# The half angle as a product with a sigmoid, in a fused tokenizer and transformer kernel

### What does this kernel compute?

```python
q = _l2norm(to_heads(q))
k = _l2norm(to_heads(k))
cos = jnp.einsum('bhsd,bhtd->bhst', q, k)
g_dist = jnp.arccos(jnp.clip(cos, -1.0 + EPS, 1.0 - EPS)) * SPHERE_RADIUS
attn_score = (1.0 + g_dist / BANDWIDTH ** 0.5) ** (-D_INTRINSIC - ALPHA)
n_r = jnp.sum(attn_score, axis=-1)
n_c = jnp.sum(attn_score, axis=-2)
k_tilde = (n_r ** (-A))[..., :, None] * attn_score * (n_c ** (-A))[..., None, :]
probs = k_tilde / jnp.maximum(jnp.sum(k_tilde, axis=-1, keepdims=True), 1e-12)
out = jnp.einsum('bhst,bhtd->bhsd', probs, v)
...
h = h + _L0_attn_ref(_layernorm(h, axis=-1), ...)
h = h + _L0_ffn_ref(_layernorm(h, axis=-1), ...)
```

### What was edited?

With c the clipped cosine, the argument of the arctangent becomes c times sigmoid(-ln(1 - c*c) / 2), which is c / (1 + sqrt(1 - c*c)). GpSimd squares c into one of four slots, ScalarE takes one logarithm of it and the sigmoid, and GpSimd multiplies by c. ScalarE's steps are put in another order, and the first normalisation goes from VectorE to ScalarE. VectorE's two clips of a sequence become one, as do its two key sums of a pair (but for pair 0) and its two value additions. The turnings of a sequence's output come one sequence later, the third output copy goes from ScalarE to VectorE, and all passes are written out.

```diff
-        STEPS_AT = [[], [("logs", 0)], [("logs", 1)],
-                    [("logs", 2), ("set", SIG_ATAN), ("tanh", 0)],
-                    [("atan", 0), ("set", LN_EXP), ("logs", 3)],
-                    [("ln", 0), ("logs", 4)], [("exp", 0), ("logs", 5)], [("logs", 6)]]
-
-        ANGLES_AT = {-1: (1, "tanh"), 1: (2, "tanh"), 3: (3, "tanh"), 5: (1, "atan"), 7: (2, "atan"), 9: (3, "atan")}
-
-        POWERS = [(1, "ln"), (1, "exp"), (2, "ln"), (3, "ln"), (2, "exp"), (3, "exp")]
-        MASS_AT = {0: 1, 1: 2, 3: 3}
+        STEPS_AT = {0: [("logs", 0), ("ln", 2)],
+                    1: [("exp", 2), ("logs", 1)],
+                    2: [("ln", 3)],
+                    3: [("logs", 2), ("exp", 3)],
+                    4: [("logs", 3), ("set", SIG_ATAN), ("half", 0), ("half", 1)],
+                    5: [], 6: [],
+                    7: [("atan", 0), ("set", LN_EXP), ("logs", 4), ("logs", 5)]}
+
+        ANGLES_AT = {-1: (2, "half"), 1: (3, "half"), 3: (1, "atan"), 5: (2, "atan"), 9: (3, "atan")}
+
+        MASS_AT = {0: 1, 2: 2, 4: 3}
+        MASS_U_AT = {5: 0, 6: 1}
+        X1_AT = 6
...
-        MASS_U_AT = {5: 0, 6: 1}
-        OUT_ON_DVE = {0, 1}
+        OUT_ON_DVE = {0, 1, 2}
+        LAST_AT = 3
...
-            every = {-1, 0, 1, 2}
-            body(-2, set(), {2})
-            body(-1, {2}, {1, 2})
-            body(0, {1, 2}, {0, 1, 2})
-            with eng.Fori(1, NG - 2) as it:
-                body(it, every, every)
-            body(NG - 2, every, {-1, 0, 1})
-            body(NG - 1, {-1, 0, 1}, {-1, 0})
-            body(NG, {-1, 0}, {-1})
+            before = set()
+            for it in range(-2, NG + 1):
+                now = {off for off in (-1, 0, 1, 2) if 0 <= it + off < NG}
+                body(it, before, now)
+                before = now
...
-            def difference(g, s):
-
-                pool.wait_ge(ln_ready, g * G + s + 1)
-                pool.tensor_tensor(sc[0:S, s, :], lnp[0:S, s % 2, :], sc[0:S, s, :], ALU.subtract).then_inc(x_ready, 1)
+            def square(g, s):
+
+                pool.wait_ge(clip_ready, g * G + s + 1)
+                if s >= SLOTS:
+                    pool.wait_ge(tan_ready, g * G + s - SLOTS + 1)
+                pool.tensor_tensor(half[0:S, s % SLOTS, :], sc[0:S, s, :], sc[0:S, s, :], ALU.mult).then_inc(square_ready, 1)
+
+            def tangent(g, k):
+
+                pool.wait_ge(half_ready, g * HV + k + 1)
+                for s in (2 * k, 2 * k + 1):
+                    pool.tensor_tensor(sc[0:S, s, :], sc[0:S, s, :], half[0:S, s % SLOTS, :], ALU.mult
+                                       ).then_inc(tan_ready, 1)
...
             def body(it, before, now):
+                out_, score, proj = 0 in now, 1 in now, 2 in now
                 for s in range(G):
-                    if 0 in now and s in MASS_AT:
+                    if score and s in (4, 6):
+                        tangent(it + 1, s // 2 - 2)
+                    if score:
+                        square(it + 1, s)
+                    if out_ and s in MASS_AT:
                         scale_values(it, MASS_AT[s])
-                    if 0 in now and s == 4:
+                    if out_ and s == 6:
                         add_bias(it)
-                    if 1 in now and s:
-                        difference(it + 1, s - 1)
-                if 1 in now:
-                    difference(it + 1, G - 1)
-                for u in range(4 if 2 in now else 0):
+                for u in range(4 if proj else 0):
                     q_heads(it + 2, u)
-
-                if 1 in now:
-                    scale_values(it + 1, 0)
+                for k in range(2, HV) if score else ():
+                    tangent(it + 1, k)
+                    if k == 2:
+                        scale_values(it + 1, 0)
...
-            def logs(it, s):
-
-                act.wait_ge(clip_ready, it * 2 * G + 2 * s + 2)
-                if s >= 2:
-                    act.wait_ge(x_ready, it * G + s - 1)
-                act.activation(lnp[0:S, s % 2, :], sc[0:S, s, :], ACT.Ln, bias=1.0)
-                act.activation(sc[0:S, s, :], sc[0:S, s, :], ACT.Ln, bias=1.0, scale=-1.0).then_inc(ln_ready, 1)
+            def logs(g, s):
+
+                act.wait_ge(square_ready, g * G + s + 1)
+                act.activation(half[0:S, s % SLOTS, :], half[0:S, s % SLOTS, :], ACT.Ln, bias=1.0, scale=-1.0
+                               ).then_inc(ln_ready, 1)
+
+            def normalise1(g):
+
+                act.wait_ge(shift1_ready, g + 1)
+                for t in range(NR):
+                    act.activation(x1[:, t, :], h_in[:, t, :], ACT.Identity, bias=shift1[:, t:t + 1],
+                                   scale=rstd1[:, t:t + 1]).then_inc(x1_ready, 1)
...
-                if step == "tanh":
-                    act.wait_ge(x_ready, g * G + 2 * k + 2)
-                    act.activation(two(k), two(k), ACT.Tanh, scale=0.25).then_inc(tanh_ready, 1)
+                if step == "half":
+                    act.wait_ge(ln_ready, g * G + 2 * k + 2)
+                    at = half[0:S, 2 * k % SLOTS:2 * k % SLOTS + 2, :]
+                    act.activation(at, at, ACT.Sigmoid, scale=-0.5).then_inc(half_ready, 1)
                 else:
-                    act.wait_ge(tanh_ready, g * HV + k + 1)
+                    act.wait_ge(tan_ready, g * G + 2 * k + 2)
                     act.activation(two(k), two(k), ACT.Arctan).then_inc(atan_ready, 1)
...
             def body(it, before, now):
+                out_, score, proj = 0 in now, 1 in now, 2 in now
                 if now == {2}:
                     act.preload_act_table_set(LN_EXP)
                 for s in range(G):
-                    if 0 in now and s not in OUT_ON_DVE:
+                    if out_ and s not in OUT_ON_DVE:
                         weighted_out(it, s)
-                    if s == 2 and 2 in now:
+                    if s == 1 and proj:
                         rstd(rstd1, mv1, mv1_ready, it + 2, rstd1_ready, rstd_order(it, 1))
-                    for step, n in STEPS_AT[s] if 1 in now else ():
-                        if step == "logs":
+                    for step, n in STEPS_AT[s]:
+                        if step == "logs" and score:
                             logs(it + 1, n)
-                        elif step == "set":
+                        elif step == "set" and score:
                             act.preload_act_table_set(n)
-                        elif step in ("tanh", "atan"):
+                        elif step in ("half", "atan") and score:
                             angle(it + 1, n, step)
-                        else:
-                            power(it + 1, n, step)
-                    if 0 in now and s:
-                        out_turned(it, s - 1)
-                if 1 in now:
-                    logs(it + 1, G - 1)
-                if 0 in now:
+                        elif step in ("ln", "exp") and out_:
+                            power(it, n, step)
+                    if s == X1_AT and proj:
+                        normalise1(it + 2)
+                    if out_ and s > 1:
+                        out_turned(it, s - 2)
+                if out_:
+                    out_turned(it, G - 2)
                     out_turned(it, G - 1)
-                    if 2 not in now:
+                if score:
+                    for step in ("ln", "exp"):
+                        power(it + 1, 0, step)
+                    for n in (6, 7):
+                        logs(it + 1, n)
+                if out_:
+                    if not proj:
                         rstd(rstd2, mv2, mv2_ready, it, rstd2_ready, rstd_order(it, 2))
-                for u in range(8 if 2 in now else 0):
+                for u in range(8 if proj else 0):
                     qk_raw(it + 2, u)
-                    if u == RSTD2_AT and 0 in now:
+                    if u == RSTD2_AT and out_:
                         rstd(rstd2, mv2, mv2_ready, it, rstd2_ready, rstd_order(it, 2))
                     if u == 4:
                         qk_norm(it + 2, 0)
-                if 2 in now:
+                if proj:
                     qk_norm(it + 2, 1)
-                if now & {0, 1}:
+                if out_ or score:
                     act.preload_act_table_set(SIG_ATAN)
                 for u in range(-1, UNITS):
-                    if u >= 0 and 0 in now:
+                    if u >= 0 and out_:
                         sigmoid(it, u)
-                    if 1 in now and u in ANGLES_AT:
+                    if score and u in ANGLES_AT:
                         angle(it + 1, *ANGLES_AT[u])
-                if 1 in now:
+                if score:
                     act.preload_act_table_set(LN_EXP)
-                    for k, step in POWERS:
-                        power(it + 1, k, step)
+                    for step in ("ln", "exp"):
+                        power(it + 1, 1, step)
...
-                for i in range(2):
```

(105 more changed lines are left out.)

### Where does the old version spend its time?

The page is one execution under the profiler, slowest core; times in us unless marked ns, Lnnn a source line. Parts: engine busy times, 40 slices in busy tenths (PEclk is TensorE's granted clock), DMA queues, the critical chain, the costliest instruction groups (busy, mean ns, idle before and its releaser), DMA issues.

```text
span 1048.5 us, 18291 instructions
## 1 busy us (share of the span) xinstructions
PE 819.4 (78%) x6962; PEld 663.5 (63%) x6962; DVE 654.4 (62%) x1464; ACT 669.5 (64%) x753; POOL 351.0 (33%) x256
## 2 busy tenths in 40 slices
PE   5979535574488886988897889788978898697797
PEld 4844213363377775776776778676866786586596
DVE  0565653463766787668765777677677678665452
ACT  1212021699987894787778777796789689767120
POOL 3033240462382064205520642164126404600100
PEclk9989665676599998999998999899999999999889
DMA  9730002010001000100110011001100000100000
GB/s 307 257 104 1 0 11 80 13 31 1 1 2 60 1 27 6 56 3 21 37 31 3 27 31 31 3 28 31 32 2 27 31 1 1 56 2 1 27 1 26
DMA packets 23311, 36.93 MB, mean 35 GB/s; under 512 B 1424, under 2 KB 20496, under 8 KB 23104
## 3 DMA queue, kind: packets, MB, share of 16 engines
q1 hardware_dynamic: 21344, 29.40, 8.5%
q0 software_dynamic: 1888, 6.36, 1.9%
HBM read 30.05 MB, written 10.75 MB: 39 GB/s over the span
## 4 chain that ended last, share of the span: by engine, by line
PE 33%; ACT 24%; DVE 17%; issue 9%; DVEq 1%; DMA 0%; POOL 0%; ACTq 0%; SPq 0%
PE ps L1331 13%; PE ps L1344 5%; DVE key_mass L1148 5%; PE ps L1386 5%; ACT scores L946 4%; ACT scores L992 4%; ACT ln_one_plus_cos L945 4%; PE ps L1295 4%; ACT scores L995 3%; DVE scores L1114 2%; ACT scores L976 2%; DVE stats L1062 1%; ACT scores L979 1%; PE ps L1280 1%; DVE sigmoid L1130 1%
## 5 line engine op out<-in xcount | busy, mean ns | idle before, releaser
L889 POOL TENSOR_TENSOR scores<-ln_one_plus_cos,scores 82x1312 f32<-82x1312 f32 x64 | 191.5, 3003 | 67.0 <-ACT scores L946 66.7
L1344 PE MATMUL ps<-w_down,hidden 128*128 128x256 f32 x576 | 150.9, 417 | 15.7 <-issue 12.6
L882 POOL TENSOR_TENSOR v_weighted<-v_weighted 82x256 f32<-82x256 f32 x64 | 39.2, 613 | 344.5 <-DVE v_weighted L1151 344.5
L1344 PEld LDWEIGHTS ps<-w_down,hidden 128*128 128x128 f32 x576 | 117.1, 210 | 36.8 <-issue 14.1
L1114 DVE TENSOR_SCALAR scores<-ps 82x656 f32<-82x656 f32 x128 | 105.4, 828 | 27.0 <-PE ps L1266 27.0
L1148 DVE TENSOR_REDUCE key_mass<-scores 82x16 f32<-82x1312 f32 x64 | 95.2, 1487 | 11.3 <-ACT scores L995 11.0
L1368 PE MATMUL ps<-ident,outT 128*82 128x128 f32 x256 | 43.9, 298 | 72.4 <-ACT outT L1007 45.3
L1331 PE MATMUL ps<-x2T,w_gate_up 128*128 128x328 f32 x384 | 93.3, 324 | 7.1 <-DVE sigmoid L1130 3.6
L1331 PE MATMUL ps<-x2T_lo,w_gate_up 128*128 128x328 f32 x384 | 90.7, 318 | 6.0 <-DVE x2T_lo L1092 6.0
L945 ACT ACTIVATE ln_one_plus_cos<-scores 82x1312 f32<-82x1312 f32 x64 | 82.7, 1292 | 15.8 <-DVE scores L1114 14.0
L1331 PE MATMUL ps<-x2T,w_gate_up_lo 128*128 128x328 f32 x384 | 90.3, 316 | 0.0
(11 more groups left out here) (189 smaller groups left out, 1713.6 us busy)
## 6 DMA issues: line engine op xcount, KB each, us to landing
h_in<-tokens SPq DMA_DIRECT2D x8, 640.0 KB, 4.4
h_bias<-tokens SPq DMA_DIRECT2D x8, 640.0 KB, 4.4
out<-h SPq DMA_DIRECT2D x8, 640.0 KB, 3.4
tokens<-in_txt SPq DMA_DIRECT2D x1, 4928.0 KB, 37.2
patches<-in_patches SPq DMA_DIRECT2D x1, 2304.0 KB, 23.3
patches<-in_patches SPq DMA_DIRECT2D x1, 1536.0 KB, 16.9
h_in<-tokens SPq DMA_DIRECT2D x8, 128.0 KB, 4.3
h_bias<-tokens SPq DMA_DIRECT2D x8, 128.0 KB, 4.2
```

The lines of the kernel that those rows point to most:

```text
L889: pool.tensor_tensor(sc[0:S, s, :], lnp[0:S, s % 2, :], sc[0:S, s, :], ALU.subtract).then_inc(x_ready, 1)
L1344: last = pe.matmul(bank(b, C), hid[:, k, ROWS[t]:ROWS[t] + P], w.d[:, k, :], start=(k == 0), stop=(k == HK - 1))
```

### How long did it take before?

| what | before |
|---|---|
| time, median of 3 runs | 1051.07 us (1046.12 to 1053.03) |
| the profiled execution's own time | 1050.34 us |
| its span | 1048.5 us |
| PE busy (matmul) | 819.4 us, 78% |
| ScalarE (ACT) busy | 669.5 us, 64% |
| VectorE (DVE) busy | 654.4 us, 62% |
| GpSimd (POOL) busy | 351.0 us, 33% |
| chain that ended last | PE 33%, ACT 24%, DVE 17%, issue 9% |

### What did the forecast say?

ScalarE paces the attention stage; its savings become waiting for GpSimd's serial chain. -1 to +2.5 us in about seven groups plus some 5 us in the first, about +8 us: 1058 us, range 1024 to 1082.

### Did it help?

Change in run time: +3.5%.

| kernel | median us | runs from .. to | ratio to the kernel before, 95% interval |
|---|---|---|---|
| before | 1052.05 | 1046.12 .. 1055.99 | 1 |
| changed | 1079.37 | 1078.73 .. 1080.10 | 1.0346 (1.0297 to 1.0396) |

The change makes the kernel 3.5% slower. The kernel before scatters (1028.05 to 1056.19 us in the runs beside the experiments), and a ratio compares runs near each kernel's fastest, so a ratio and the quotient of two medians differ by up to 1%.

The account below looks back on a forecast made before the run.

Parts of the forecast that it names:

- that wait: MLP's end: last pair's products follow the scalings, end near 557.7; last Arctan holds back a sigmoid from 556.18 to about 560.1.
- The down projection then starts no earlier: Loop's end: written-out bodies remove PE's 2.96 us idle on issue, but the sigmoid held back to about 560.1 offsets it.
- the first pass: First group: some 5 us more, since GpSimd has nothing to hide behind there.
- a serial chain of 30 us: Attention stage: products, squares, bias addition, scalings and last logarithm after the first half-angle sigmoid; query-key pass starts -2 to +3 us.
- the logarithms that were dropped: Attention stage: one logarithm fewer per sequence, 8 x 1.29 = 10.3 us of ScalarE per group; the saving becomes waiting for GpSimd.
- the 6.5 us of idle time that was filled: Before the query-key pass: about 7 us of pair 0's logarithms and power steps move to where ScalarE idles 6.54 us.
- Its terms: -1 to +2.5 us in each of about seven groups, some 5 us more in the first, summed to about +8 us.
- four angle and six power steps: Attention stage: ScalarE sets the pace with these and two logarithms per sequence, running almost without a gap.
- Its 2.5 us for the normalisation on ScalarE: Attention stage: six normalisations come to ScalarE, an estimated 2.5 us.
- The strongest way to the other side: Loop's end: PE's gap goes (2.96 and 2.7 us, seven times) while GpSimd keeps up, 1015 us; faster overall given 0.32.

### Why was the prediction right on the main waits and wrong on their price?

**The main cause.** The changed kernel is 3.5% slower, and one place costs more than that. GpSimd's last two products of a group (cosine times sigmoid, 6.0 us) come right after a scaling of the values that waits for VectorE's key sums. The last Arctan waits for the products, two MLP sigmoids wait behind the Arctan, and PE starts the down projection after a gap of 3.8 us and at a mean granted clock of 0.62 (1.00 without the gap). With the scaling moved behind those products and nothing else changed, the kernel took 1039.66 us in place of 1079.37, and was no longer clearly apart from the kernel before (ratio 1.0023, 0.9972 to 1.0073).

**Right: that wait.** The prediction worked out that the products end 6.0 us behind the scaling and hold back the Arctan and a sigmoid by about 4 us. The trace shows 5.97 us, and 3.69 us of waiting.

**Wrong: its price.** The failed step is "The down projection then starts no earlier", which entered the sum as nothing in all seven passes. It took PE's gap at the loop's jump (2.7 to 3.6 us in the kernel before) as a gap at every pass end, to be set off against the new wait. Only four of seven pass ends have the jump. At these the stretch from the table load ahead of the angle steps to the down projection grew by 0.3 to 1.1 us; at the other three, which had no gap, by 3.7 to 3.8 us. That is 14.1 us in all, half of the 28.8 us by which the span grew.

**Short: the first pass.** Its extra cost was put at 5 us, and is 11.0: 7.0 until the query-key part ends and 4.0 in the angle steps behind it. There is no MLP of another group to fill the time, and ScalarE and GpSimd only take turns. Another 1.5 us fall into the next attention stage, and 2.0 lie ahead of the first score step; their cause stays open.

**Right in the main: the attention stage.** The prediction foresaw a serial chain of 30 us, nearly all on GpSimd, from the first half-angle sigmoid to the query-key pass, which would wait for the chain's last logarithm and start between 2 us earlier and 3 us later than before. That GpSimd's chain decides is shown: with four of its products cut to 82 of 1312 columns, their results left unfinished, the kernel took 1020.39 us, 59.0 less, and of the 10.5 us taken out of each pass 7 to 8 arrived. So the logarithms that were dropped, 10.3 us a group, and the 6.5 us of idle time that was filled became waiting for GpSimd.

That the trace has 30.1 us from the first product to the query-key pass (507.28 to 537.37) is in part luck. GpSimd's four squares took 9.5 us and not 12 (2.37 us each, not 3.0), and GpSimd was through at 533.03. ScalarE, held up before, then still had a power step and two logarithms to end, 4.3 us in place of 1.3. The last link was another one too: PE began the pass at 535.13, before the last logarithm ended at 537.35. PE followed VectorE's residual additions, which had stood idle 3.50 us for GpSimd's bias addition.

Counted from PE's down projection, ScalarE's first query-key step comes after 62.0 to 63.2 us. Before, it came after 59.4 to 61.2 us, and after 66.8 in the one pass that was held up by VectorE's normalisation. Apart from that one the passes are 0.9 to 3.8 us later, at the late end of the forecast and a little beyond. The sum over the groups came out small (+1.1 us) because that pass became shorter, and because the last group's stretch fell by 7.1 us, which the prediction did not foresee; which edit did that stays open.

Three numbers of the prediction do not hold by themselves. Its terms (seven times -1 to +2.5 us, and 5 us) have their middle at +10 us, not +8. It counted four angle and six power steps in the attention stage, where the trace of the kernel before has two and eight; no term used them. Its 2.5 us for the normalisation on ScalarE named no row, and 3.05 us were measured.

**The strongest way to the other side** had PE's jump gap really go, at 5.7 us a pass and seven times, for 1015 us. The gap does go, but it stood at four pass ends, and there the gaps and the slower matmuls behind them come to 18.5 us in the trace. Written-out passes alone gave 1055.07 us (ratio 1.0040, 0.9999 to 1.0080): in the profiled run four passes lost 6.4 to 8.2 us each because VectorE's normalisation met GpSimd's passes and took 7.4 us in place of 2.0. With that normalisation on ScalarE as well they gave 1034.85 us (ratio 0.9885, 0.9836 to 0.9933). Both are parts of the change, and together they pay. The rest of the change, with the angle's new form and this order of GpSimd's work, takes more than they give; its other edits (VectorE's merged steps, the later turnings) were not tried alone.

### What carries over to other kernels?

Moving work off a busy engine pays only if the engine that takes it is not in the dependence chain of the same stage: ask for each moved step who waits for its result, and how long the serial chain through the idle engine becomes. In an engine's fixed order, a step that waits for another engine must not stand ahead of one that a third engine needs soon; here moving one scaling behind two products was worth 39.7 us. Price a gap by each of its occurrences: it stood at four pass ends out of seven, and the change paid at all seven.

### What did the runs show of the hardware?

VectorE's normalisation from SBUF to SBUF (six 128x256 f32 instructions) took 2.02 us when it fell between two GpSimd passes and 7.40 us when GpSimd worked on two 82x1312 tiles in a row beside it, ending 1.1 us after GpSimd's second pass. In the first score pass, where one GpSimd pass was already under way, it took 3.83 us. On ScalarE it took 3.05 us, beside GpSimd passes or not. The Trainium skill, SBUF — State Buffer, section "Who interferes with whom", says that VectorE in a two-port mode, which tensor_scalar can enter, and GpSimd take the shared port pair for a whole instruction while the other blocks; the trace agrees that VectorE waits, at 5.4 us a meeting with two GpSimd passes; it does not show in which mode VectorE worked. Whether these meetings also make the scatter of the kernel before, 28 us over its runs, was not tried.

At each of the four jumps back PE idled 2.7 to 3.6 us on "issue", and not at the pass ends without a jump. The Trainium skill, Runtime: NRT & Kernel Launch, section "Instruction fetch mechanics", says that a taken branch out of the fetched window forces a fetch before the engine goes on; the trace agrees with a stall, and with the passes written out these gaps were gone. Behind the gaps of 3.60, 2.96 and 3.34 us the next twelve matmuls had a mean granted clock of 0.64, 0.50 and 0.63, partly or wholly at the lower level (1.2 GHz); behind the one of 2.73 us it was 1.00, the upper level (2.4 GHz).

GpSimd squared a tile of 82x1312 f32 in 2.37 us but took 3.00 us for the product of two such tiles. The square reads one tile as both operands and writes another, while the product writes over one of its two operands; which of the two differences counts was not tried.
